# Edge sums of a graph layer: from windows of 16 destinations to pairs of 32

## The chip, the core and the metric

The kernel runs on one core of a Trainium2 chip. The engines are named as the profile names them: PE is TensorE's matmuls and PEld its weight loads, DVE is VectorE, ACT is ScalarE, POOL is GpSimd, SP is SyncE, which issues most DMAs. The metric is the time of one execution on the device in microseconds, as the median of several runs.

## The reference

Two graph attention layers over 3125 nodes and 53125 edges, and behind them a feed-forward layer of 8 experts of which each node uses two:

```python
def _gat(x, src, dst, W, a_src, a_dst, b, heads, ch, concat):
    h = (x @ W).reshape(n, heads, ch)
    es = (h * a_src).sum(-1)
    ed = (h * a_dst).sum(-1)
    e = jax.nn.leaky_relu(es[src] + ed[dst], SLOPE)
    m = jax.ops.segment_max(e, dst, num_segments=n)
    w = jnp.exp(e - m[dst])
    den = jax.ops.segment_sum(w, dst, num_segments=n)
    alpha = w / den[dst]
    msg = h[src] * alpha[:, :, None]
    out = jax.ops.segment_sum(msg, dst, num_segments=n)
    ...
h = _gat(x, src, dst, W1, a1_src, a1_dst, b1, HEADS, HID, True)      # 4 heads of 64
h = jax.nn.relu(_layernorm(h, ln_g, ln_b))
out = _gat(h, src, dst, W2, a2_src, a2_dst, b2, 1, D_OUT, False)     # 1 head of 256
```

The edges arrive sorted by destination; 50000 of them are random pairs in both directions, 3125 are loops.

## The kernel before

The destinations lie in 25 tiles of 128, a tile in 8 windows of 16. A tile is summed in one of two ways.

**Dense**, tiles 0 to 12 (`ND` = 13). The kernel counts how many edges go from each source to each destination of a tile, as one matrix of counts for each tile. A window's edges fit in three groups of 128, its *visits*. For a visit DVE makes two matrices of ones and zeros (`onehots`, L1509 and three times L1512 or one), PE multiplies them (`visit`, L1117). With the counts there, a tile's sums are a product over all 25 source tiles: ACT fills the scores (L979 in layer 1, L1058 in layer 2), DVE makes them the weights and multiplies by the counts (L1790, L1866), PE multiplies them with the rows of the source tile (L1252, L1324). One source tile of such a product is a *step*. Layer 1 has blocks of 1, 3, 3, 3 and 3 destination tiles (`B1`), so 5 x 25 = 125 steps; layer 2 has six blocks of 2 and one of 1 (`B2`), 7 x 25 = 175 steps. Counts of block b are made by visits in the steps of block b - 1 and stored for layer 2.

**By edges**, tiles 13 to 24. Two windows are a *pair* (`PAIR` = 6 groups of 128 edges, 46 pairs). For each group POOL gathers 128 source rows from memory by an indirect DMA (`gather_rows`, L748 to L755), in slots for 3 pairs in layer 1 and for 4 in layer 2 (`ROW_SLOTS`). DVE compares each edge's destination with the 16 of its window (`hits`, L1693) and makes the weights (`pair_weights1`, L1708 and L1713; `pair_weights2` in layer 2), PE multiplies weights and rows (`pair`, L1203), ACT takes the sums out (`pair_out`, L941). That is 276 gathers in each layer.

The order of the work is written out: every engine runs through the same list of steps, and tables say at which step a pair, a visit, a normalisation or a turn to the next layer's rows stands. `PAIR1` spreads the pairs over steps 28 to 112 of layer 1, `PAIR2` over 3 to 159 of layer 2. In layer 1 the blocks have 0, 12, 14, 13 and 7 pairs. Each engine executes its own list in order; semaphores are all that ties the engines together.

What else the change touches: the edges' keys are read from memory in runs of 32 (L736 on POOL, in the prologue), taken apart by DVE in two halves of 98 windows (`unpack`, nine operations each, the second at step 3), transposed by PE and taken out by ACT (`keys_out`); `row_indices` at step 10 makes from them the row numbers and destinations of the pairs (five operations of DVE). Sums of a path for other data, here zeros, are loaded by SP into `XB` and `XE` before each tile is normalised (L655 to L661), in one queue with the loads of counts (L637 to L640) and the stores of the next layer's rows (L677). POOL clears columns of the pair weights once for each layer (L762, L774).

Of the kernel before, what the change touches and what calls it, by code (L numbers as in the profile page):

```python
# [5 lines left out]
P = 128  # L6
# [21 lines left out]
GROUPS, GW = 2, NW // 2  # L28
VISITS = 3
RUN = 32  # L30
RUNS = VISITS * P // RUN
# [12 lines left out]
ND = 13  # L44
# [4 lines left out]
PAIR = 2 * VISITS  # L49
PAIRS = (NW - DW) // 2  # L50
EDGE_TILES = range(ND, NT)
PER_STEP = 3
# [4 lines left out]
W2_AT, W_STEP = 3072, VISITS * P + WIN  # L57
# [10 lines left out]
assert NW == GROUPS * GW and (ROWS * P + VISITS * P) <= PAD_ROWS * P  # L68
assert LOOP_ROWS <= ND and GW <= DW and (NW - DW) % 2 == 0
# [28 lines left out]
PAIR1 = [28 + p * 86 // PAIRS for p in range(PAIRS)]  # L98
PAIR2 = [3 + p * 160 // PAIRS for p in range(PAIRS)]
# [25 lines left out]
def plan1():  # L125
    groups = [Group(range(t0, t0 + k), True, NT * (b + 1)) for b, (t0, k) in enumerate(B1)]
    for t in range(ND, NT, 2):
        tl = range(t, min(t + 2, NT))
        groups.append(Group(tl, False, PAIR1[last_pair(tl[-1])]))
# [68 lines left out]
ROWS_AT = {1: "edge0", 3: "edge1", 5: "edge2"}  # L198
# [3 lines left out]
_a, _b = 2, 0  # L202
# [7 lines left out]
VB2 = [1] + [ROWS_OF[(j - 1) * NT + 9] for j in range(1, len(B2))]  # L210


def build(nc, x, src, dst, g_w1, g_a1s, g_a1d, g_b1, g_lng, g_lnb, g_w2, g_a2s, g_a2d, g_b2,
# [11 lines left out]
    v_windows = dram("v_windows", (len(EDGE_TILES), PER_TILE, HEADS, WIN))  # L225
# [7 lines left out]
    with ExitStack() as ctx:  # L233
# [6 lines left out]
        def sems(name, n):  # L240
# [5 lines left out]
        ring_a = sb("ring_a", [P, 6272])  # L246
        spare = sb("spare", [P, 2048])
        vbb = sb("vbb", [P, 2560 + PAIR * T1W])
        ohs = sb("ohs", [P, 4, VISITS, P], bf16)
        ohk = sb("ohk", [P, 8, KEYS], bf16)  # L250
        lo_s = sb("lo_s", [P, NW, VISITS], bf16)
        kk_s = sb("kk_s", [P, VISITS, NW])
# [33 lines left out]
        hit = sb("hit", [P, PAIR * HEADS * WIN])  # L286
# [21 lines left out]
        wb_p = sb("wb_p", [P, GROUPS])  # L308
# [11 lines left out]
        stw = sb("stw", [P, 2 * GROUPS])  # L320
        r0_i = sb("r0_i", [P, GROUPS], i32)
        r0_f = sb("r0_f", [P, GROUPS])
        rows_i = sb("rows_i", [P, GROUPS, RUNS], i32)
# [272 lines left out]
        def _(sp):  # L596
# [1443 lines left out]
```

## Time and profile before

| | us |
|---|---|
| median of 3 runs | 1554.47 |
| lowest and highest | 1553.43, 1555.88 |
| the profiled execution | 1555.21 |
| its span | 1553.3 |
| layer 1, block 0 and its wait | 101.3 to 167.7 |
| layer 1, blocks 1 to 3 | 167.7 to 548.7 |
| layer 1, block 4 | 548.7 to 648.7 |
| switch to layer 2 | 648.7 to 680.9 |
| layer 2 | 680.9 to 1061.1 |
| routing, experts, end | 1061.1 to 1553.3 |

The profile is of one execution. A stage is cut where PE's first matmul of the next one stands. In a stage the busy time of an engine is held against the length of the stage, then one looks at what the busiest engine waits for. A mean duration of a group is that of one instruction from its start to its end; matmuls are pipelined, so for PE the busy time divided by the count says what one adds.

### The profile page before, as it was taken

How to read it: one execution, taken by the hardware profiler on the slowest of the kernel's cores; microseconds unless marked ns; L12 is line 12 of the kernel's file. 1: busy time of each engine (PE TensorE's matmuls, PEld its weight loads, DVE VectorE, ACT ScalarE, POOL GpSimd, SP SyncE). 2: the span in 40 equal slices, each digit the busy share in tenths (PEclk: the TensorE clock that was granted, in tenths of full speed). 3: DMA queues.
4: the chain of work that ended last, by engine and by line, in shares of the span. 5: the costliest groups of instructions: out<-in, count | busy, mean ns of one | idle time of the engine just before them, and what ended most of it. 6: DMA issues, size and time to landing. Idle time of an engine off the chain costs nothing.

```text
span 1553.3 us, 22030 instructions
## 1 busy us (share of the span) xinstructions
PE 1290.1 (83%) x6462; PEld 991.7 (64%) x6463; DVE 868.8 (56%) x2601; ACT 726.2 (47%) x1834; POOL 761.9 (49%) x710
## 2 busy tenths in 40 slices
PE   0757799989899999758898969873699999999990
PEld 0545455546555655346677758662699999999980
DVE  6769797788799767524565646657511111111115
ACT  0347665656557666524454635531034344335330
POOL 3300778777768883047777777730422222222220
PEclk9979899999999999969999979986699999999995
DMA  7011733733643471234554554522022222121116
GB/s 224 5 42 62 196 106 95 195 95 98 166 121 104 132 223 40 97 99 117 168 173 133 182 165 135 158 79 78 11 95 95 91 95 94 34 95 37 35 32 251
DMA packets 124735, 172.93 MB, mean 111 GB/s; under 512 B 54467, under 2 KB 94458, under 8 KB 124655
## 3 DMA queue, kind: packets, MB, share of 16 engines
q0 software_dynamic: 32544, 88.53, 20.2%
q1 hardware_dynamic: 86800, 78.89, 16.1%
q10 hardware_dynamic: 5310, 4.58, 0.9%
q8 instruction: 34, 0.56, 0.1%
q14 instruction: 47, 0.38, 0.1%
HBM read 137.30 MB, written 34.64 MB: 111 GB/s over the span
## 4 chain that ended last, share of the span: by engine, by line
PE 59%; DVE 19%; DMA 8%; issue 5%; POOL 5%; ACT 4%; SPq 1%; ACTq 1%; DVEq 0%; POOLq 0%
PE bank L1370 13%; PE bank L1378 12%; PE bank L1203 11%; PE bank L1252 11%; PE bank L1324 6%; POOL arena L754 4%; DMA arena<-rows,idx_e 4%; DVE ring_a L1790 3%; DVE ohk L1512 2%; PE bank L1117 2%; PE bank L1235 1%; PE bank L1139 1%; DMA arena<-ytab 1%; DVE ohs L1509 1%; DVE st L1446 1%
## 5 line engine op out<-in xcount | busy, mean ns | idle before, releaser
L754 POOL DMA_INDIRECT arena<-rows,idx_e x462 | 502.2, 1087 | 208.0 <-issue 102.8
L1252 PE MATMUL bank<-ring_a,slots 128*65 128x384 f32 (+1 forms) x1000 | 347.8, 462 | 39.7 <-DVE ring_a L1790 35.0
L979 ACT ACTIVATE ring_a<-vbb,slots 128x384 f32<-128x384 f32 (+1 forms) x500 | 243.8, 562 | 14.2 <-DMA vbb<-v_rows 11.3
L1252 PEld LDWEIGHTS bank<-ring_a,slots 128*65 128x65 f32 x1000 | 139.5, 144 | 167.0 <-issue 100.7
L1324 PE MATMUL bank<-h2t,ring_a 128*128 128x257 f32 x650 | 180.9, 415 | 61.1 <-DVE ring_a L1866 61.0
L1203 PE MATMUL bank<-arena,ring_a 128*128 128x257 f32 (+1 forms) x924 | 225.4, 395 | 0.0
L1203 PEld LDWEIGHTS bank<-arena,ring_a 128*128 128x128 f32 x924 | 184.4, 200 | 37.9 <-issue 5.4
L1790 DVE SCALAR_TENSOR_TENSOR ring_a<-ring_a,arena 128x1536 f32<-128x1536 f32 (+1 forms) x125 | 192.7, 1542 | 19.7 <-ACT ring_a L979 14.4
L1082 ACT ACTIVATE ring_a<-bank,cols 128x128 f32<-128x128 f32 x432 | 128.6, 371 | 157.7 <-PE bank L1370 157.4
L1324 PEld LDWEIGHTS bank<-h2t,ring_a 128*128 128x128 f32 x650 | 123.8, 202 | 93.0 <-DVE ring_a L1866 77.2
L1866 DVE SCALAR_TENSOR_TENSOR ring_a<-ring_a,p,arena 128x256 f32<-128x256 f32 (+1 forms) x175 | 79.8, 464 | 135.5 <-ACT ring_a L1058 131.3
L1959 DVE TENSOR_SCALAR ring_a<-bank,cols 128x128 f32<-128x128 f32 x110 | 40.1, 406 | 174.2 <-PE bank L1353 174.2
L792 POOL DMA_INDIRECT ring_a<-xtab,gi x55 | 53.3, 969 | 165.3 <-DVE gi L1951 151.8
L754 POOL DMA_INDIRECT vbb<-rows,idx_e x90 | 107.9, 1199 | 36.7 <-issue 21.9
L1370 PEld LDWEIGHTS bank<-ring_a,arena 128*128 128x128 f32 x1056 | 123.1, 192 | 1.7
L1370 PE MATMUL bank<-ring_a,arena 128*128 128x128 f32 x1056 | 123.2, 275 | 0.0
L797 POOL DMA_INDIRECT ytab<-ring_a,si x55 | 54.3, 988 | 135.4 <-DVE ring_a L1966 135.1
L1378 PE MATMUL bank<-arena,ring_a 128*128 128x256 f32 x528 | 119.4, 379 | 0.0
L1117 PE MATMUL bank<-ohk,ohs 128*128 128x400 bf16 x312 | 106.6, 348 | 9.3 <-ACT XE L941 7.2
L1378 PEld LDWEIGHTS bank<-arena,ring_a 128*128 128x128 f32 x528 | 97.7, 190 | 11.9
L941 ACT ACTIVATE XE<-bank 32x65 f32<-32x65 f32 x184 | 39.9, 217 | 130.8 <-PE bank L1203 99.7
L1965 DVE COPY si<-vecs 128x1 int32 x54 | 8.3, 154 | 157.2 <-PE bank L1378 133.0
(276 smaller groups left out, 1727.6 us busy)
## 6 DMA issues: line engine op xcount, KB each, us to landing
counts_all<-arena SPq DMA_DIRECT2D x13, 800.0 KB, 10.2
arena<-counts_all SPq DMA_DIRECT2D x13, 800.0 KB, 6.1
arena<-in_L_ffn_W SPq DMA_DIRECT2D x8, 1024.0 KB, 7.5
arena<-rows,idx_e POOLq DMA_INDIRECT x462, 2.9
arena<-ytab SPq DMA_DIRECT2D x4, 1280.0 KB, 10.6
XB<-general_sums SPq DMA_DIRECT2D x38, 130.0 KB, 3.2
vbb<-in_L_ffn_W SPq DMA_DIRECT2D x4, 1024.0 KB, 5.1
spare<-in_L_ffn_W SPq DMA_DIRECT2D x4, 1024.0 KB, 7.7
```

Source lines behind the costliest of these rows:

```text
L754: pool.indirect_dma_start(to[:, k, 0:width], None, table, bass.IndirectOffsetOnAxis(idx_e[:, m * PAIR + k:m * PAIR + k + 1], 0)).then_inc( ...
L797: pool.indirect_dma_start(ytab, bass.IndirectOffsetOnAxis(si[:, 0:1], 0), ys, None).then_inc(s_sc, 16)
L979: ins = act.activation(S1[q % SLOTS1][:, h * k * P:(h + 1) * k * P].rearrange("p (t n) -> p t n", n=P), vb1[:, 0:k, h, :], ACT.Copy, scale ...
L1082: act.activation(hid[:, f, :], bank[HB[f // 2]][:, (f % 2) * P:(f % 2 + 1) * P], ACT.Gelu, bias=cols[:, ds(e * FC + f, 1)]).then_inc(s_hg, 1)
L1117: pe.matmul(bank_of(("window", w))[:, 0:KEYS], ohs[:, w % 4, v, :], ohk[:, u % 8, :], start=(v == 0), stop=(v == VISITS - 1)).then_inc(s_v ...
L1203: pe.matmul(sums[:, 0:width], weights_of(k), slot_of(n)[0][:, k, 0:width], start=(start and k == 0), stop=(stop and k == PAIR - 1)).then_i ...
L1252: pe.matmul(bank[h][0:CH + 1, 0:w_], slots[:, s, h * (CH + 1):(h + 1) * (CH + 1)], S1[q % SLOTS1][:, h * w_:(h + 1) * w_], start=(s == 0), ...
L1324: ins = pe.matmul(bank[(j % 2) * 2 + i][:, 0:W2T], S2[q2 % SLOTS2][:, i * P:(i + 1) * P], h2t[:, s, 0:W2T], start=(s == 0), stop=(s == NT ...
L1370: ins = pe.matmul(bank[HB[f // 2]][:, (f % 2) * P:(f % 2 + 1) * P], fw1[c][:, k, f * P:(f + 1) * P], xeT[:, k, :], start=(k == 0), stop=(k ...
L1378: ins = pe.matmul(bank[3][:, 0:D], hid[:, f, :], fw2[c][:, f, :], start=(f == 0), stop=(f == FC - 1))
L1790: v.scalar_tensor_tensor(a, a, 1.0, C1[b][:, s, 0:k * P].unsqueeze(1).broadcast_to([P, HEADS, k * P]), ALU.max, ALU.mult).then_inc(s_a, 1)
L1866: v.scalar_tensor_tensor(a, a, p2[:, s, 0:1], C2[j % 2][:, 0:k, s, :], ALU.add, ALU.mult).then_inc(s_a, 1)
```

## The change

`ND` becomes 12: tiles 0 to 11 are dense, 12 to 24 go by edges. A pair is no longer two windows of three visits but 32 destinations in a row, whose edges fit in five groups (`PAIR` = 5, `PW` = 32). There are 50 pairs, 250 gathers in each layer. Keys of the edge tiles are read and taken apart by pairs, in a second group of their own, so that row numbers and destinations come out of it directly, and `row_indices` is gone. The weights of a pair have 5 x 128 columns. The `B1` line is as before, and gives blocks of 1, 3, 3, 3 and 2 tiles; `B2` gives six blocks of 2, so 150 steps in layer 2. The pairs stand at steps 30 to 114 (0, 12, 15, 14 and 9 in the blocks) and at 3 to 135 of layer 2. The loads of `XB` and `XE` stand six steps ahead of a normalisation and not three. POOL clears the weights of layer 2 and gathers that layer's first four pairs before it reads the flag for the other path.

```diff
-ND = 13
+ND = 12
 DW = ND * PER_TILE
 B1 = ((0, 1),) + tuple((t, min(3, ND - t)) for t in range(1, ND, 3))
 B2 = tuple((t, min(2, ND - t)) for t in range(0, ND, 2))
 Q1, Q2 = len(B1) * NT, len(B2) * NT
-PAIR = 2 * VISITS
+PAIR = 5
+PW = 2 * WIN
 PAIRS = (NW - DW) // 2
...
-PAIR1 = [28 + p * 86 // PAIRS for p in range(PAIRS)]
-PAIR2 = [3 + p * 160 // PAIRS for p in range(PAIRS)]
+PAIR1 = [Q1 - 95 + p * 86 // PAIRS for p in range(PAIRS)]
+PAIR2 = [3 + p * (Q2 - 15) // PAIRS for p in range(PAIRS)]
...
-                for g, i, t in tiles_at(G1, norm_of, q, -3):
+                for g, i, t in tiles_at(G1, norm_of, q, -6):
...
-            pool.wait_ge(s_ix, 1)
+            pool.wait_ge(s_lk, 2)
             for n in range(PAIRS):
                 gather_rows(n, rows1, T1W)
+            pool.wait_ge(s_mm, Q1 * HEADS)
+            pool.wait_ge(s_pv, PAIRS * PAIR)
+            pool.memset(ring_a[:, W2_AT:W2_AT + P // PW * W_PAIR], 0.0).then_inc(s_wz, 1)
+            pool.wait_ge(s_ht, 16 * NT)
+            for n in range(PAIRS, PAIRS + ROW_SLOTS[1]):
+                gather_rows(n, rows2, T2W)
             pool.wait_ge(s_fl, 2)
             wide2 = pool.value_load(flags[0:1, 1:2], min_val=0, max_val=1)
             with pool.If(wide2 > 0):
                 general_layer(1, 1)
             pool.wait_ge(s_gen, 2)
-            pool.wait_ge(s_mm, Q1 * HEADS)
-            pool.wait_ge(s_pv, PAIRS * PAIR)
-            pool.memset(ring_a[:, W2_AT:W2_AT + PER_TILE * VISITS * P], 0.0).then_inc(s_wz, 1)
-            pool.wait_ge(s_ht, 16 * NT)
-            for n in range(PAIRS, 2 * PAIRS):
+            for n in range(PAIRS + ROW_SLOTS[1], 2 * PAIRS):
                 gather_rows(n, rows2, T2W)
...
+            def unpack_pairs():
+                v.wait_ge(s_rg[1], 16 * GROUP_R[1])
+                v.wait_ge(s_ut, 1)
+                r = slice(0, GROUP_N[1])
+                e = Gk[1][r]
+                v.tensor_scalar(u_src[r], e, 0xFFF, None, ALU.bitwise_and)
+                link(v.tensor_scalar(u_dst[r], e, 12, None, ALU.logical_shift_right))
+                v.tensor_copy(f_src[r], u_src[r])
+                link(v.tensor_scalar(f_pdl[r], u_dst[r], wb_p[r, 1:2], None, ALU.subtract))
+                v.sem_inc(s_un, 1)
...
             def pair_weights1(p):
...
+                o = hits(p, HEADS)
                 g, s_in, there = slot_of(p)
                 v.wait_ge(s_in, there)
                 v.wait_ge(s_ve[t % 2], 16 * ((t - ND) // 2 + 1))
                 after(v, s_pv, (p - 1) * PAIR)
-                o = hits(p, HEADS)
-                w, m = W1x[p % 2], HEADS * WIN
...
-                for q in range(2):
-                    ins = v.scalar_tensor_tensor(w[:, q], w[:, q], 1.0, o[:, q].rearrange("p v (h d) -> p v h d", h=HEADS), ALU.max, ALU.mult)
-                ins.then_inc(s_pw, 1)
+                w, m = W1[p % 2], HEADS * PW
+                link(v.tensor_tensor(w.rearrange("p e (h d) -> p e h d", h=HEADS),
+                                     g[:, :, W1T:T1W].unsqueeze(3).broadcast_to([P, PAIR, HEADS, PW]),
+                                     ve1[t % 2][:, k * m:(k + 1) * m].rearrange("p (h d) -> p h d", h=HEADS).unsqueeze(1).broadcast_to([P, PAIR, HEADS, PW]),
+                                     ALU.mult))
+                v.scalar_tensor_tensor(w, w, 1.0, o, ALU.max, ALU.mult).then_inc(s_pw, 1)
```

The pair weights on DVE, in block 1 of layer 1. Before (a row is a line of the kernel, an operation and its tiles; `x2` says twice in a row):

```order
L1790 SCALAR_TENSOR_TENSOR ring_a<-ring_a,arena 128x1536
L1693 TENSOR_TENSOR hit<-iota_w,dst_e 128x384
L1708 TENSOR_TENSOR ring_a<-arena,vbb 128x2x12x16
L1713 SCALAR_TENSOR_TENSOR ring_a<-ring_a,hit 128x12x16 x2
L1509 TENSOR_TENSOR ohs<-iota_b,lo_s 128x384
L1512 TENSOR_SCALAR ohk<-iota_k,kk_s 128x400 x3
```

The same place after:

```order
L1805 SCALAR_TENSOR_TENSOR ring_a<-ring_a,arena 128x1536
L1710 TENSOR_TENSOR hit<-iota_w,dst_e 128x640
L1726 TENSOR_TENSOR ring_a<-arena,vbb 128x640
L1730 SCALAR_TENSOR_TENSOR ring_a<-ring_a,hit 128x640
L1543 TENSOR_TENSOR ohs<-iota_b,lo_s 128x384
```

The operations stand where they stood, one fewer and wider. Next, SP's queue at the end of layer 1, from the last block's sums on. Before:

```order
L677 DMA rows<-h2t 128x258 x5
L640 DMA arena<-counts_all 128x3200 x2
L673 DMA vbb<-in_L_ffn_W 128x2x1024
L677 DMA rows<-h2t 128x258
L658 DMA XB<-general_sums 128x260
L677 DMA rows<-h2t 128x258
L658 DMA XB<-general_sums 128x260 x2
L677 DMA rows<-h2t 128x258 x3
L680 DMA spare<-in_L_ffn_W 128x8x256
```

After:

```order
L673 DMA rows<-h2t 128x258 x2
L654 DMA XB<-general_sums 128x260
L673 DMA rows<-h2t 128x258
L654 DMA XB<-general_sums 128x260
L636 DMA arena<-counts_all 128x3200 x2
L669 DMA vbb<-in_L_ffn_W 128x2x1024
L673 DMA rows<-h2t 128x258 x4
L676 DMA spare<-in_L_ffn_W 128x8x256
```

Both loads of the last block's `XB` moved ahead of the loads of the counts of layer 2's second block; before, three of them stood behind these. The third place is POOL's list from the end of layer 1's gathers to layer 2's (`vbb` and `arena` hold the slots). Before, behind the reading of the flag (L768), whose branch ends at L769:

```order
L740 REGISTER_ALU
L740 COMPARE_AND_BRANCH
L769 UNCONDITIONAL_BRANCH
L774 MEMSET ring_a 128x3072
L754 DMA arena<-rows,idx_e 128x258 x276
```

After:

```order
L750 DMA arena<-rows,idx_e 128x264 x10
L765 MEMSET ring_a 128x2560
L750 DMA arena<-rows,idx_e 128x258 x20
L770 TENSOR_LOAD flags
L770 ISA x2
L771 COMPARE_AND_BRANCH
```

The clearing and 20 of the gathers moved ahead of the reading of the flag.

## Rows read from the trace of the kernel before

**Rows 1.** stages: length; PE, PEld, DVE, ACT, POOL busy; clock; DMA share, GB/s

```profile
101.30:167.70 66.40, 43.54 (x278) 33.78 (x278) 58.40 (x163) 44.56 (x132) 9.30 (x8) 0.86 0.32 101
167.70:548.70 381.00, 363.71 (x1402) 211.99 (x1403) 322.37 (x698) 243.54 (x596) 294.09 (x239) 0.97 0.47 128
548.70:648.70 100.00, 93.92 (x336) 51.31 (x335) 67.81 (x126) 64.94 (x153) 41.11 (x31) 0.97 0.37 105
648.70:680.90 32.20, 9.83 (x43) 6.62 (x41) 11.60 (x54) 8.81 (x22) 3.22 (x2) 0.66 0.32 111
680.90:1061.10 380.20, 320.90 (x1392) 265.12 (x1392) 214.19 (x856) 178.10 (x395) 265.01 (x276) 0.90 0.49 143
```

**Rows 2.** windows of POOL, layer 1's gathers and layer 2's

```profile
156.20:599.00 442.80, 344.50 (x276) 0.96 0.49 136
680.30:1029.70 349.40, 265.58 (x276) 0.92 0.52 153
```

**Rows 3.** timeline of DVE in block 0: start us, us, engine, line, operation, tiles

```profile
109.03 0.35 DVE L1495 TENSOR_SCALAR h2t<-h2t 98x384 int32<-98x384 int32 x1
...
112.27 0.56 DVE L1503 TENSOR_TENSOR h2t<-h2t 98x384 f32<-98x384 f32 x1
...
129.17 0.44 DVE L1685 SCALAR_TENSOR_TENSOR idx_e<-spare,lo_s 128x276 int32<-128x276 f32 x1
```

**Rows 4.** groups by line and shape, DVE: count | busy us, mean ns

```profile
L1933 DVE TENSOR_TENSOR arena<-iota_w,pa 128x480 f32<-128x480 f32 x10 | 13.6, 1362 | 0.0
...
L1931 DVE TENSOR_TENSOR h2t<-iota_w,pb 128x640 f32<-128x640 f32 x10 | 8.1, 814 | 0.0
```

**Rows 5.** chain that ended last, blocks 3 and 4: start, us, what

```profile
546.21 2.63 PE bank L1203 x12
548.84 2.58 PE bank L1252 x8
...
647.65 8.23 DMA XB<-general_sums
...
671.24 1.12 PE bank L1235 x4
677.52 2.66 POOL ring_a L774
```

**Rows 6.** DVE by line and shape, blocks 1 to 3; last: idle before

```profile
L1790 DVE SCALAR_TENSOR_TENSOR ring_a<-ring_a,arena 128x1536 f32<-128x1536 f32 x77 | 135.0, 1753 | 12.9 <-ACT ring_a L979 8.3 <-ACT arena L845 2.7 <-DVE vpe L1453 1.1
L1512 DVE TENSOR_SCALAR ohk<-iota_k,kk_s 128x400 bf16<-128x400 f16 x213 | 61.2, 343 | 0.8 <-PE bank L1117 0.8
L1509 DVE TENSOR_TENSOR ohs<-iota_b,lo_s 128x384 bf16<-128x384 bf16 x71 | 39.1, 551 | 0.0
L1713 DVE SCALAR_TENSOR_TENSOR ring_a<-ring_a,hit 128x192 f32<-128x192 f32 x80 | 25.1, 355 | 1.4
...
L1708 DVE TENSOR_TENSOR ring_a<-arena,vbb 128x384 f32<-128x384 f32 x27 | 14.9, 553 | 0.0
```

**Rows 7.** chain that ended last, end of layer 2

```profile
1028.73 3.97 DMA arena<-rows,idx_e
...
1041.45 4.43 PE bank L1203 x12
```

**Rows 8.** groups of PE behind layer 2's last pair; last: idle before

```profile
L1324 PE MATMUL bank<-h2t,ring_a 128*128 128x257 f32 x30 | 11.1, 492 | 2.4 <-DVE ring_a L1866 2.4
```

**Rows 9.** timeline of DVE in block 1

```profile
172.12 1.75 DVE L1790 SCALAR_TENSOR_TENSOR ring_a<-ring_a,arena 128x1536 f32<-128x1536 f32 x1
173.79 0.55 DVE L1693 TENSOR_TENSOR hit<-iota_w,dst_e 128x384 f32<-128x384 f32 x1
...
176.55 1.75 DVE L1790 SCALAR_TENSOR_TENSOR ring_a<-ring_a,arena 128x1536 f32<-128x1536 f32 x1
```

**Rows 10.** timeline of POOL at the same time

```profile
173.15 1.53 POOL L754 DMA_INDIRECT arena<-rows,idx_e  x1 [0.30 <-issue]
...
177.57 1.55 POOL L754 DMA_INDIRECT vbb<-rows,idx_e  x1 [0.30 <-issue]
```

More of the change, by code:

```diff
@@ L48 @@
 Q1, Q2 = len(B1) * NT, len(B2) * NT
-PAIR = 2 * VISITS
+PAIR = 5
+PW = 2 * WIN
 PAIRS = (NW - DW) // 2
 EDGE_TILES = range(ND, NT)
+GROUP_N, GROUP_V = (DW, PAIRS), (VISITS, PAIR)
+GROUP_R = tuple(n * P // RUN for n in GROUP_V)
 PER_STEP = 3
@@ L196 @@
         _b += 1
-ROWS_AT = {1: "edge0", 3: "edge1", 5: "edge2"}
+ROWS_AT = {1 + 2 * _k: f"edge{_k}" for _k in range((len(EDGE_TILES) + 3) // 4)}
 for _j in range(1, len(B2)):
@@ L209 @@
         _b += 1
-VB2 = [1] + [ROWS_OF[(j - 1) * NT + 9] for j in range(1, len(B2))]
+VB2 = [B1[0][1]] + [ROWS_OF[(j - 1) * NT + 9] for j in range(1, len(B2))]
 def build(nc, x, src, dst, g_w1, g_a1s, g_a1d, g_b1, g_lng, g_lnb, g_w2, g_a2s, g_a2d, g_b2,
@@ L1096, in _ @@
             pe.wait_ge(s_F, 1)
-            for g in range(GROUPS):
+            for g, (first, step) in enumerate(((0, 1), (DW, 2))):
+                n = GROUP_N[g]
                 for e in range(2):
-                    ins = pe.matmul(bank[4][0:GW, 2 * g + e:2 * g + e + 1], F[:, g * GW + e:g * GW + e + GW], ones[:, 0:1], start=True, stop=True)
+                    at = first + e * step
+                    ins = pe.matmul(bank[4][0:n, 2 * g + e:2 * g + e + 1], F[:, at:at + (n - 1) * step + 1:step], ones[:, 0:1], start=True, stop=True)
             ins.then_inc(s_st, 1)
@@ L1147, in _ @@
                         visit(*FIRST_VISITS[u], u)
+            for u in range(2 * (NT + 2 - 13), N_FIRST):
+                visit(*FIRST_VISITS[u], u)
             def extremes(layer, heads):
@@ L1195, in _ @@
             pe.wait_ge(s_ex, 1)
-            for h in range(HEADS):
-                ins = pe.matmul(bank[7][:, h * P:(h + 1) * P], v1[:, 0, h:h + 1].broadcast_to([P, P]), ident[:, :], start=True, stop=True)
-            ins.then_inc(s_vb, 1)
+            for t in range(B1[0][1]):
+                after(pe, s_vbs, t)
+                for h in range(HEADS):
+                    ins = pe.matmul(bank[7][:, h * P:(h + 1) * P], v1[:, t, h:h + 1].broadcast_to([P, P]), ident[:, :], start=True, stop=True)
+                ins.then_inc(s_vb, 1)
             pe.transpose(bank[6][0:NT * HEADS, 0:P], v1[:, :, :].rearrange("p t h -> p (t h)"), ident[:, :]).then_inc(s_vT, 1)
@@ L1519, in _ @@
                 if n == 8:
-                    unpack(0)
+                    unpack()
                 if 13 <= n < 13 + N_FIRST // 2:
@@ L1531, in _ @@
                     v.tensor_copy(ed1[:, t, :], ps[:, D + HEADS:D + 2 * HEADS]).then_inc(s_HE, 1)
+            for u in range(2 * (NT + 3 - 13), N_FIRST):
+                onehots(*FIRST_VISITS[u], u)
             v.wait_ge(s_HS, NT)
```

209 lines of the change are left out of this document (100 added, 109 removed).

## Prediction

> **What bounds the kernel now.** I read the busy time by stage first [rows 1], because the share over the whole run mixes stages with different limits. Prologue, routing, experts and tail hold nothing that the change touches, so the argument lies in four places: block 0, the other blocks of layer 1, the switch between the layers, and layer 2. Block 0 (first row) is bound by VectorE: 58.4 of 66.4 us busy, TensorE only 43.5. Blocks 1 to 3 (second row) are bound by TensorE, 363.7 of 381.0 us, with VectorE at 322.4 behind it. Block 4 (third row) is bound by TensorE too, 93.9 of 100.0. The switch (fourth row) is a chain of short steps in which no engine is a third busy or much more. Layer 2 (fifth row) has TensorE at 320.9 of 380.2, but there the gathers set the pace: GpSimd issues one every 349.4 / 276 = 1.266 us from the first to the last [rows 2]; 0.962 of it is the gather and 0.305 the issue between two of them. In layer 1 the same 276 gathers take 442.8 us [rows 2], since it often waits for a slot and is lengthened beside VectorE; there it is not the limit.
>
> **The change part by part.** The sum is made against the profiled execution, 1555.2 us, which stands 0.7 us above the median.
>
> Block 0. The nine operations of the second unpack run from 109.03 to 112.83, and five more make the row indices, the last of them 0.44 us [rows 3]. Nine become four on 640 columns, each between the 0.35 of the narrow ones [rows 3] and the 0.814 of a TENSOR_TENSOR of 640 [rows 4]; nearest are the narrow ones of one input, so about 2 us in the place of 3.9, and the five (some 2 us) are gone. VectorE sets the end here, so **-4** (-2 to -5). The 8 further run gathers of the prologue are issued long before anybody reads them, and cost nothing.
>
> Blocks 1 to 3. They hold 39 pairs before (steps 28 to 99) and 41 after. On TensorE a pair costs 12 matmuls, 2.63 us [rows 5]; ten cost 2.19. So 39 x 0.44 less, and two pairs more: -17.2 + 4.4 = -12.8 us. VectorE gets dearer. Before, a pair is two TENSOR_TENSOR of 384, 0.553 each, and two operations of 192, 0.355 each: 1.82 us [rows 6]. After, it is two TENSOR_TENSOR of 640, 0.814 each [rows 4], and one SCALAR_TENSOR_TENSOR of 640, which lies between 0.355 for 192 and 1.753 for 1536 [rows 6]: by the line through both, 0.355 + 448 x 1.398/1344 = 0.82. Together 2.45 us, 0.63 more. That is 41 x 2.45 - 39 x 1.82 = +29.5 us; against it tile 12's 24 visits are gone, 24 x 0.343 and 8 x 0.551 [rows 6] = -12.6. VectorE goes from 322.4 to about 339 us, TensorE from 363.7 to 351. TensorE stays ahead on paper, by so little that stalls will eat part of the 12.8. I take **-10** (-16, if waits of TensorE on VectorE vanish as well, to +8, if VectorE becomes the limit).
>
> Block 4 has two tiles in the place of three. A step of eight matmuls of 384 columns is 2.58 us [rows 5]; at 256 columns two thirds of it: 25 x 0.86 = -21.5. It gets nine pairs for seven, 9 x 2.19 - 7 x 2.63 = +1.3. The gathers for these pairs, which this block waits for now, come earlier, since there are 26 fewer of them. VectorE goes down as well (weights of 1024 for 1536 columns, by the line above 1.22 for 1.75, 25 x 0.53 = -13, against 9 x 2.45 - 7 x 1.82 = +9 for the pairs). I take **-20** (-15 to -23).
>
> The end of layer 1. The load of the last sums takes 8.23 us from 647.65 [rows 5], and lies open: the last step ended at 648.7, and the norms can't begin before it has landed. After, both last loads stand ahead of the counts of block 1, at norm minus six steps, and are there in time. What is left is the copy of the block's sums out of the banks, which I put at 2 us: of the 7.2 us behind the last step, 5 go. The block also has one tile less to normalise; three take from 655.9 to 672.4, where the last turn ends [rows 5]; a third of it is 5 us, but tile 24's work falls into the same stretch. Together **-7** (-3 to -10). GpSimd now clears the weight columns before it waits for the flags, and issues 20 gathers before it reads them. The clearing, 2.66 us from 677.52 [rows 5], stands right ahead of the first gather today; the last row of layer 2's table leaves TensorE at 672.4, and is in memory at about 676.4, if its way there takes the 4 us in which a gather's rows land [rows 7] (an estimate). So layer 2's gathers start **-4** earlier (0 to -4.5; 0 if the table and not the clearing comes last).
>
> Layer 2. 26 gathers fewer at 1.266 us: **-33**. TensorE has less as well (25 steps of one tile and 52 matmuls of pairs are gone), and VectorE's four pair operations of 160 for 96 columns are cheap, so the gathers stay the limit. But slots get shorter in time: four pairs of slots cover 4 x 5 x 1.266 = 25.3 us after, 30.4 before. The last gather of before is issued at 1028.73 and its pair runs on TensorE from 1041.45 for 4.43 us [rows 7]: 17 us from gather to free slot, which fits in 25.3. Where TensorE is late it will not, and I add **+4** (0 to 12).
>
> The end of layer 2 gets longer. After the last pair 15 steps of one tile follow now, 30 matmuls of 0.37 us [rows 8]; after the change 14 steps of two tiles, 56 matmuls: 26 x 0.37 = 9.6 us more, of which the 2.4 us that TensorE waits for weights there [rows 8] may hide some. Then two tiles are normalised and not one. **+8** (+3 to +12).
>
> A rule is to be weighed here. Gathers in layer 1 that run beside the weights of a dense step are longer: the one at 177.57 takes 1.55 us, and ends 0.82 us after the weights that began at 176.55 [rows 9, 10]. The one at 173.15 takes 1.53, and ends 0.81 us after the weights that began at 172.12, though a pair's hits began at 173.79 behind them [rows 9, 10]. So the pair's operations lengthen no gather that I see. The Trainium skill, "SBUF — State Buffer", section "Who interferes with whom", says that a VectorE operation with two inputs in SBUF contends with a GpSimd instruction that reads SBUF; by that the wider pair operations would hold GpSimd back as the weights do. The rows of the weights agree with it, those of the pair don't; the sum goes by the rows, and the rule's own result is rival two.
>
> The sum: -4 - 10 - 20 - 7 - 4 - 33 + 4 + 8 = **-66**. 1555.2 - 66 = 1489 for a profiled execution, and 0.7 below it for the median: **1488 us**.
>
> **The rivals.** One: VectorE becomes the limit of blocks 1 to 3. For it: 339 us busy, and a queue of fixed order, in which it also stands waiting for gathers and for TensorE; against it: its idle time of 381.0 - 322.4 = 58.6 us is three times what it gets on top. The blocks then gain nothing or lose 8: 1506 us.
>
> Two: the pair operations lengthen gathers. 50 x 0.63 = 32 us more on GpSimd in layer 1, at most. It has 26 x (0.305 + 1.25) = 40 us less to do there, so only waits in block 4 remain as they are: 1494 us.
>
> Three: layer 2 is no longer paced by gathers, since slots come free too late or half-speed stretches of TensorE (granted clock 0.90 there [rows 1]) hold it. Of the 33 us some 15 are left: 1506 us.
>
> Four, slower: operations of 640 columns with inputs repeated by a stride of zero run like the slow TENSOR_TENSOR of 480 columns, 1.362 us [rows 4], and not like that of 640. A pair then costs 3 x 1.362 x 640/480 = 5.45 us. Layer 1 from block 1 on has VectorE busy 322.4 + 67.8 = 390.2 now; without the old pairs (46 x 1.82 = 84) and the 26 us that go otherwise 280 are left, and 50 x 5.45 makes 553, against a stage of 481. That is +72, and with the -36 of the other places 1591 us. It decides from 4.7 us a pair on, where 280 + 50 x 4.7 = 481 + 36. Against it: today's pair operations are of that form, and take 0.55 for 384.
>
> That the change doesn't do what its words say holds for one phrase: the first 25 steps of layer 1 are still those of one tile, in the order of both. So there are five blocks, of 1, 3, 3, 3 and 2 tiles, and no gain from a dropped block is in the sum.
>
> **How the numbers follow.** The forecast 0.63, rival one 0.17, two 0.06, three 0.09, four 0.05. A measurement of this kernel tells about 0.2%, 3 us, from no change. All but rival four are faster by far: 0.95; of rival four I leave 0.01 within 3 us and 0.04 beyond: same 0.01, slower 0.04. The forecast's own terms reach from some 1466 to 1500 (not all ends at once), rivals one to three end at 1494 to 1506 with a few us around them. The range 1464 to 1512 leaves out rival four and the outermost ends, some 0.15 to 0.2.
>
> **What would show it.** Per pair in layer 1 three VectorE operations of 0.8 us each: at 1.3 or more, rival four. Blocks 1 to 3 at 365 to 375 us with TensorE at least 94% busy; if VectorE is busier than TensorE and TensorE waits for it, rival one. Mean duration of a gather in layer 1 near 1.25: at 1.35 or more, rival two. In layer 2 one gather every 1.27 us with few waits for a pair: long waits there are rival three. The gap between the last step of layer 1 and the first gather of layer 2 should fall from 32 to about 20 us, and the stretch from the last gather's issue to the end of layer 2 rise from 32 to about 40. The forecast is wrong if block 4 doesn't fall to some 80 us, or if VectorE's queue turns the dearer pair into waits of TensorE.

## The result, and the profile after

The changed kernel takes 1508.26 us in the median of 8 runs (1503.17 to 1509.22), where the kernel before took 1555.18 beside it: a ratio of 0.9687 (95% interval 0.9667 to 0.9707). It is faster by 47 us; 66 had been forecast, 1488, with 1464 to 1512 as the range, so the time lies inside it, near its upper end. The profiled execution took 1514.68, six above the median, so single stages of it are read with some us of play. Three runs below leave layer 1 as it is here (the two on the switch and the one on layer 2's gathers): in them blocks 1 to 3 took 388.7 to 389.3 us and block 4 89.1 to 90.9.

The stages after, in the columns of [rows 1] (block 0, blocks 1 to 3, block 4, the switch, layer 2):

```profile
102.20:163.80 61.60, 40.82 (x283) 30.78 (x283) 54.89 (x153) 44.85 (x131) 8.42 (x8) 0.94 0.34 110
163.80:551.00 387.20, 350.73 (x1320) 198.26 (x1321) 352.67 (x638) 241.36 (x597) 281.01 (x210) 0.96 0.45 119
551.00:644.30 93.30, 80.11 (x344) 56.12 (x344) 65.36 (x128) 55.89 (x160) 42.86 (x34) 0.88 0.34 96
644.30:668.80 24.50, 9.64 (x33) 6.24 (x33) 11.05 (x54) 8.34 (x22) 6.50 (x6) 0.64 0.41 147
668.80:1015.40 346.60, 296.24 (x1284) 243.27 (x1284) 219.36 (x839) 189.31 (x392) 240.35 (x246) 0.91 0.49 144
```

In blocks 1 to 3, VectorE (the third busy time) went from 322.4 to 352.7 us and is now as busy as TensorE, 350.7; the stage got longer, 387.2 for 381.0. And the gathers of both layers, as in [rows 2]:

```profile
153.20:606.40 453.20, 332.29 (x250) 0.95 0.45 123
663.30:983.80 320.50, 244.62 (x250) 0.91 0.53 154
```

Layer 2 has 26 gathers less and 28.9 us less between the first and the last. Layer 1 has 26 less as well, and they take 10 us *longer*: a gather costs 332.3 / 250 = 1.33 us there, 1.25 before.

| | forecast | before | after | moved |
|---|---|---|---|---|
| block 0, to the first step of block 1 | -4 | 66.4 | 61.6 | -4.8 |
| blocks 1 to 3 | -10 | 381.0 | 387.2 | +6.2 |
| block 4 | -20 | 100.0 | 93.3 | -6.7 |
| last step to layer 2's first gather | -11 | 31.6 | 19.0 | -12.6 |
| first to last gather of layer 2 | -29 | 349.4 | 320.5 | -28.9 |
| last gather to the first step of routing | +8 | 40.7 | 44.9 | +4.2 |

The last step of layer 1 is the end of the third row of stages, the first step of routing the first VectorE operation behind the logits (1070.43 before, 1028.75 after). The rows sum to -42.6, block 0 began 0.9 later, and the span fell by 41.6. So the loss against the forecast lies in layer 1: 16 us in blocks 1 to 3 and 13 in block 4, or 18 and 10 by the three runs. Of the 34 us forecast for block 0 and the blocks of layer 1, 5 came; what makes the kernel faster is mostly the switch and layer 2.

The prices of the pair's operations are those of the prediction. VectorE by line and shape, blocks 1 to 3, as in [rows 6]:

```profile
L1546 DVE TENSOR_SCALAR ohk<-iota_k,kk_s 128x400 bf16<-128x400 f16 x189 | 61.9, 382 | 0.0
L1730 DVE SCALAR_TENSOR_TENSOR ring_a<-ring_a,hit 128x640 f32<-128x640 f32 x42 | 34.7, 826 | 1.4
L1543 DVE TENSOR_TENSOR ohs<-iota_b,lo_s 128x384 bf16<-128x384 bf16 x63 | 34.7, 550 | 0.0
L1710 DVE TENSOR_TENSOR hit<-iota_w,dst_e 128x640 f32<-128x640 f32 x42 | 34.2, 815 | 0.0
L1726 DVE TENSOR_TENSOR ring_a<-arena,vbb 128x640 f32<-128x640 f32 x28 | 22.9, 818 | 3.7 <-DMA arena<-rows,idx_e 3.5
```

0.826 and 0.815 us stand where 0.82 and 0.814 were forecast. The first row is the surprise: 24 visits less, and the operation that they share takes 61.9 us in sum as before (61.2), since one takes 0.382 us for 0.343.

### The profile page after: what moved, and what is told of

It is laid out like the page before. It is cut to its first block, busy times and chain, and to the rows that moved or that the text cites. A ratio compares the mean times of both kernels' runs of the same rounds, so it can differ in the third digit from the quotient of the medians.

```text
span 1511.7 us, 21472 instructions
## 1 busy us (share of the span) xinstructions
PE 1237.8 (82%) x6284; PEld 959.3 (63%) x6285; DVE 900.3 (60%) x2528; ACT 727.1 (48%) x1841; POOL 734.6 (49%) x666
## 4 chain that ended last, share of the span: by engine, by line
PE 58%; DVE 22%; DMA 8%; issue 5%; ACT 3%; POOL 2%; SPq 1%; ACTq 0%; DVEq 0%; POOLq 0%
PE bank L1381 13%; PE bank L1389 12%; PE bank L1263 10%; PE bank L1214 10%; PE bank L1335 5%; DMA arena<-rows,idx_e 4%; DVE ring_a L1805 4%; DVE ohk L1546 3%; POOL arena L750 2%; PE bank L1123 2%; DVE ohs L1543 2%; DVE st L1468 1%; PE bank L1146 1%; PE bank L1246 1%; DMA arena<-ytab 1%
## 5 line engine op out<-in xcount | busy, mean ns | idle before, releaser
L750 POOL DMA_INDIRECT arena<-rows,idx_e x420 | 467.7, 1114 | 236.8 <-issue 92.9
L1263 PE MATMUL bank<-ring_a,slots 128*65 128x384 f32 (+2 forms) x1000 | 326.7, 443 | 64.3 <-DVE ring_a L1805 58.8
L982 ACT ACTIVATE ring_a<-vbb,slots 128x384 f32<-128x384 f32 (+2 forms) x500 | 233.2, 541 | 11.5 <-DMA vbb<-v_rows 9.6
L1214 PE MATMUL bank<-arena,ring_a 128*128 128x257 f32 (+1 forms) x840 | 211.7, 402 | 0.1
L1335 PE MATMUL bank<-h2t,ring_a 128*128 128x257 f32 x600 | 166.9, 412 | 50.4 <-DVE ring_a L1880 49.6
L1214 PEld LDWEIGHTS bank<-arena,ring_a 128*128 128x128 f32 x840 | 170.9, 204 | 37.5 <-issue 5.7
L1805 DVE SCALAR_TENSOR_TENSOR ring_a<-ring_a,arena 128x1536 f32<-128x1536 f32 (+2 forms) x125 | 179.1, 1434 | 11.1 <-ACT ring_a L982 8.8
L1335 PEld LDWEIGHTS bank<-h2t,ring_a 128*128 128x128 f32 x600 | 113.6, 201 | 80.4 <-DVE ring_a L1880 65.0
L1880 DVE SCALAR_TENSOR_TENSOR ring_a<-ring_a,p,arena 128x256 f32<-128x256 f32 x150 | 71.3, 482 | 104.7 <-ACT ring_a L1062 101.2
L1389 PEld LDWEIGHTS bank<-arena,ring_a 128*128 128x128 f32 x528 | 97.7, 190 | 11.9
L1123 PE MATMUL bank<-ohk,ohs 128*128 128x400 bf16 x288 | 96.7, 343 | 9.0 <-ACT XE L943 4.2
```

What stands on the lines that cost most here:

```text
L750: pool.indirect_dma_start(to[:, k, 0:width], None, table, bass.IndirectOffsetOnAxis(idx_e[:, m * PAIR + k:m * PAIR + k + 1], 0)).then_inc( ...
L982: ins = act.activation(S1[q % SLOTS1][:, h * k * P:(h + 1) * k * P].rearrange("p (t n) -> p t n", n=P), vb1[:, 0:k, h, :], ACT.Copy, scale ...
L1123: pe.matmul(bank_of(("window", w))[:, 0:KEYS], ohs[:, w % 4, v, :], ohk[:, u % 8, :], start=(v == 0), stop=(v == VISITS - 1)).then_inc(s_v ...
L1214: pe.matmul(sums[:, 0:width], weights_of(k), slot_of(n)[0][:, k, 0:width], start=(start and k == 0), stop=(stop and k == PAIR - 1)).then_i ...
L1263: pe.matmul(bank[h][0:CH + 1, 0:w_], slots[:, s, h * (CH + 1):(h + 1) * (CH + 1)], S1[q % SLOTS1][:, h * w_:(h + 1) * w_], start=(s == 0), ...
L1335: ins = pe.matmul(bank[(j % 2) * 2 + i][:, 0:W2T], S2[q2 % SLOTS2][:, i * P:(i + 1) * P], h2t[:, s, 0:W2T], start=(s == 0), stop=(s == NT ...
```

## The experiments

Ratios are to the kernel before, run beside each kernel on the same chip. Two theories were held against each other for layer 1. A: VectorE, whose pairs got dearer, sets the length of blocks 1 to 3. B: the gathers do, since they got longer and three slots of five gathers cover less time than three of six.

**VectorE's work taken away and added.** The hits were left out, so that every edge counted for all 32 destinations:

```diff
-                o = hits(p, HEADS)
+                o = hit[:, :].rearrange("p (e m) -> p e m", e=PAIR)
+                if p == 0:
+                    link(v.memset(hit[:, :], 1.0))
+                after(v, s_pw, p)
```

> The hits of layer 1's pairs are left out (the mask is all ones, set once), so each pair costs VectorE 0.82 us less; nothing else changes. Theory A (VectorE's queue sets the length of blocks 1 to 3, busy 352.7 of 387.2 us): 42 pairs x 0.82 = 34 us less work there; blocks 1 to 3 fall to what TensorE needs, 351 busy plus some 15 of waits, so to about 366, and block 4 by a few us since gathers find their slots free earlier; the whole at about 1480 to 1487. Theory B (the gathers set it, since they take 1.33 us for 1.25 and three slots of five cover less time): blocks 1 to 3 stay within 5 us of 387, the whole at 1503 or more.

1486.17 us (0.9549 of before, 0.9528 to 0.9570). Then they were computed twice:

```diff
-                v.tensor_tensor(o.rearrange("p (e k d) -> p e k d", e=PAIR, k=copies),
+                ins = v.tensor_tensor(o.rearrange("p (e k d) -> p e k d", e=PAIR, k=copies),
...
+                if copies > 1:
+                    link(ins)
+                    v.tensor_tensor(o.rearrange("p (e k d) -> p e k d", e=PAIR, k=copies),
...
```

> The hits of layer 1's pairs are computed twice, one after the other: about 0.85 us more for VectorE in each pair. Theory A: blocks 1 to 3 grow by nearly all of 42 x 0.85 = 36 us, to 415 to 423; the whole at 1540 to 1555. Theory B: the extra work falls into VectorE's waits for gathers, blocks 1 to 3 grow by less than 15 us, the whole stays below 1525.

1524.26 us (0.9784, 0.9756 to 0.9811). Blocks 1 to 3 and block 4 without hits, then blocks 1 to 3 with hits twice:

```profile
164.70:538.80 374.10, 347.18 (x1320) 197.46 (x1321) 322.36 (x597) 241.50 (x598) 278.22 (x211) 0.97 0.47 124
538.80:624.20 85.40, 77.95 (x344) 55.08 (x344) 59.91 (x120) 55.90 (x161) 36.61 (x33) 0.93 0.37 103
```

```profile
164.00:573.50 409.50, 357.99 (x1320) 199.14 (x1320) 386.01 (x680) 242.01 (x598) 277.37 (x210) 0.95 0.43 113
```

VectorE's busy time moved by -30.3 and by +33.3 us, the blocks by -13.1 and by +22.3. So a us more of VectorE costs about two thirds of a us in these blocks, and a us taken away gives back less than half; against the 389 us of the three runs it is 0.6 and 0.5. Both blocks came out between the numbers of A and of B (374 us, where A had 366 and B 382 or more; 409.5, where A had 415 or more and B less than 402). Of the whole times, the first lies in A's range and the second just in B's. Without hits the mean gather is shorter too, 1.293 us, so that run takes a little more away than VectorE's time. VectorE is one of two limits that lie close together. With hits twice VectorE stands idle for 23.5 us of 409.5, and TensorE waits for it; without hits TensorE is busy for 347 of 374.

**The gathers of layer 1 taken away**, the fifth of each pair from the fourth pair on, whose slot keeps old rows:

```diff
...
-                for k in range(PAIR):
+                for k in range(PAIR - 1 if ROW_SLOTS[0] <= n < PAIRS else PAIR):
```

> From the fourth pair of layer 1 on the fifth gather of each pair is left out (old rows stand in the slot); VectorE and TensorE do the same work. Theory A: blocks 1 to 3 fall by less than 6 us; block 4, in which VectorE waits 13 us for gathers, falls by about that. The whole at 1488 to 1500. Theory B: blocks 1 to 3 fall by 15 to 20 us as well, the whole at 1470 to 1480.

1491.88 us (0.9591, 0.9569 to 0.9613). Its blocks 1 to 3, and block 4:

```profile
163.40:542.90 379.50, 349.28 (x1320) 198.21 (x1320) 346.93 (x638) 241.13 (x597) 241.33 (x172) 0.97 0.41 109
542.90:626.30 83.40, 76.81 (x344) 54.40 (x344) 65.02 (x128) 55.85 (x160) 30.48 (x24) 0.94 0.31 88
```

Blocks 1 to 3 lose 7.7 us (9.5 against the three runs), block 4 loses 9.9 (6 to 7.5), and is now 3 us above the forecast. So block 4 was waiting for gathers, and blocks 1 to 3 less: theory A was nearer, and the whole lies in its range, but its "less than 6" was passed.

**What a further operation of the pair's last form does to gathers.**

```diff
...
                 o = hits(p, HEADS)
+                link(v.scalar_tensor_tensor(o, o, 1.0, o, ALU.max, ALU.mult))
```

> In place of the second computing of the hits, one further SCALAR_TENSOR_TENSOR of 640 columns on the mask alone, of the same price (0.83 us). If only VectorE's time counts, the same as with hits computed twice, within 4 us, and the mean gather of layer 1 as there. If that form holds gathers up (a gather beside it took 1.21 us for 0.95 to 1.03), the mean gather of layer 1 is longer by 0.05 us or more than with hits computed twice, and the time may be some 5 to 10 us longer still.

1530.38 us (0.9832, 0.9811 to 0.9854), 6 us above hits twice. But layer 1's mean gather is 1.322 us, against 1.309 with hits twice; in the changed kernel and the three runs with its layer 1 it lies between 1.310 and 1.329. So the 0.05 us did not come. It has one dependent step more in each pair than its neighbour, which makes up an unknown part of the 6 us. As a test of the gathers' price this one is inconclusive.

**Pairs further apart.**

```diff
-PAIR1 = [Q1 - 95 + p * 86 // PAIRS for p in range(PAIRS)]
+PAIR1 = [Q1 - 95 + p * 91 // PAIRS for p in range(PAIRS)]
```

> The pairs of layer 1 are spread over steps 30 to 119 and not 30 to 114: 11, 14, 14 and 11 in the blocks for 12, 15, 14 and 9. If blocks 1 to 3 are held by VectorE and TensorE about alike, two pairs less there take off 2 x 3 = 6 us and block 4, where VectorE and TensorE have 13 and more us to spare, grows by 0 to 4: 1503 to 1508. If block 4 is held by the gathers' order, it grows by as much as the others lose or more, since the last pair now stands 5 steps later: 1508 to 1515.

1501.15 us (0.9648, 0.9632 to 0.9663), 7 below the change. Blocks 1 to 3 and block 4:

```profile
163.80:534.40 370.60, 342.42 (x1299) 193.68 (x1300) 345.37 (x626) 238.77 (x585) 264.83 (x198) 0.97 0.44 115
534.40:634.20 99.80, 82.58 (x356) 57.49 (x357) 69.81 (x131) 57.76 (x169) 60.72 (x46) 0.93 0.45 122
```

That is 2 us below the range for two limits that lie close together, and the sizes are others than expected. Blocks 1 to 3 fall by 16.6 us and not by 6, though VectorE has only 7.3 us less to do there and TensorE 8.3; block 4 takes back 6.5, and 5.4 us go at the switch, whose first gather comes 24.4 us after the last step. So about half of the 16.6 us is waiting that went. A likely reason is how the pairs lie between the other work, since a pair moved by a step can make the other engine wait or not; the run moves two pairs out of these blocks as well, so it does not show this reason alone. The last 5.4 us were then tried alone, with the pairs as in this run and tile 24 normalised five steps earlier (the changed kernel sets the norm of this single tile eight steps further behind its last pair than it does for two tiles):

```diff
...
-        groups.append(Group(tl, False, PAIR1[last_pair(tl[-1])] + 8 * (2 - len(tl))))
+        groups.append(Group(tl, False, PAIR1[last_pair(tl[-1])] + 3 * (2 - len(tl))))
```

> As the run with the pairs spread to step 119, and tile 24, whose last pair stands there, is normalised five steps earlier (its norm at step 125, where the changed kernel has it, and not at 130). There the stretch from the last step to the first gather of layer 2 was 24.4 us, with the change 19.0. If tile 24's late norm is what cost the 5 us, it falls to 19 to 20 here, and the whole to 1494 to 1498. If the turns at the end are late for another reason, no difference: 1500 to 1503.

1499.98 us (0.9632, 0.9608 to 0.9657); the first gather came 20.9 us after the last step. The stretch is shorter by 3.5 us, where 4 to 5 had been expected, the median by 1 and not by 3 or more, and the intervals of the two lie on each other. Which of them is better stays open; both beat the changed kernel.

**The two edits at the switch, each undone.** First the lead of the loads:

```diff
-                for g, i, t in tiles_at(G1, norm_of, q, -6):
+                for g, i, t in tiles_at(G1, norm_of, q, -3):
```

> The lead of the loads of XB and XE is three steps again and not six; all else as changed. By the prediction's step the load of the last block's sums then stands behind the loads of counts again and lies open: from the last step of layer 1 to the first gather of layer 2 it is 19 us with the change, 22 to 25 here; the whole 3 to 6 us more, 1511 to 1514. If tile 24's work or the turns hide it anyway, no difference of 2 us or more.

1512.56 us (0.9715, 0.9700 to 0.9730), 4 more than with the change; from the last step to the first gather it is 24.6 us and not 19.0. Then GpSimd's list:

```diff
-            pool.wait_ge(s_mm, Q1 * HEADS)
-            pool.wait_ge(s_pv, PAIRS * PAIR)
-            pool.memset(ring_a[:, W2_AT:W2_AT + P // PW * W_PAIR], 0.0).then_inc(s_wz, 1)
-            pool.wait_ge(s_ht, 16 * NT)
-            for n in range(PAIRS, PAIRS + ROW_SLOTS[1]):
-                gather_rows(n, rows2, T2W)
             pool.wait_ge(s_fl, 2)
...
             pool.wait_ge(s_gen, 2)
-            for n in range(PAIRS + ROW_SLOTS[1], 2 * PAIRS):
+            pool.wait_ge(s_mm, Q1 * HEADS)
+            pool.wait_ge(s_pv, PAIRS * PAIR)
+            pool.memset(ring_a[:, W2_AT:W2_AT + P // PW * W_PAIR], 0.0).then_inc(s_wz, 1)
+            pool.wait_ge(s_ht, 16 * NT)
+            for n in range(PAIRS, 2 * PAIRS):
                 gather_rows(n, rows2, T2W)
```

> GpSimd's list at the switch is as before: first the flag of layer 2, then the clearing of the weights (2560 columns, some 2.2 us), then all gathers; all else as changed. By the prediction's step the first gather comes 4 us later than with the change, 23 us and not 19 after the last step of layer 1; since TensorE's first step of layer 2 comes at 24.5 either way, layer 2 then lasts until 4 us later, the whole 1511 to 1514. If the flag itself comes later than the table (it waits for VectorE's tables and ScalarE), up to 8 us.

1514.19 us (0.9721, 0.9703 to 0.9738). The chain that ended last, in this kernel, then in the changed one (start us, us, what):

```profile
664.18 0.17 DVE flags L1596
...
665.30 2.23 POOL ring_a L770
...
667.68 0.95 POOL arena L750
```

```profile
660.39 0.39 ACT h2t L967
660.80 2.25 DMA rows<-h2t
663.05 0.26 issue
663.31 0.95 POOL arena L750
```

With the old list the gathers wait for the flag, and the clearing behind it is on the path; with the new one the first gather follows the last row of the table by 0.26 us. That is worth 4.4 us of start (23.4 against 19.0 after the last step), and 6 of the time. For both edits the interval of the ratio overlaps a little with that of the change, so it is the stretches that show what each is worth, more than the whole times.

**The gathers of layer 2 taken away**, the fifth of each pair from the fifth pair on:

```diff
...
-                for k in range(PAIR):
+                for k in range(PAIR - 1 if n >= PAIRS + ROW_SLOTS[1] else PAIR):
```

> From the fifth pair of layer 2 on the fifth gather of each pair is left out (old rows stand in the slot); TensorE, VectorE and ScalarE do the same work. If the gathers set the pace of layer 2 (one each 1.28 us from the first to the last), 46 x 1.28 = 59 us less of them; TensorE is busy for 296 of 347 us, so the stage (343 to 347) falls to some 305 to 315, and the whole to 1468 to 1480. If layer 2 is held by slots, TensorE or VectorE instead, the stage falls by less than 10 us.

1466.56 us (0.9428, 0.9411 to 0.9445). Layer 2:

```profile
669.00:975.80 306.80, 277.22 (x1284) 233.15 (x1284) 218.33 (x839) 189.43 (x392) 194.42 (x200) 0.97 0.49 142
```

It falls from 346.6 (342 to 345 in the other runs with the same list of layer 2) to 306.8, as expected if gathers set its pace; TensorE is now busy for 277 of 307 us.

**Four blocks of three**, what the change's words say:

```diff
-B1 = ((0, 1),) + tuple((t, min(3, ND - t)) for t in range(1, ND, 3))
+B1 = tuple((t, min(3, ND - t)) for t in range(0, ND, 3))
...
-PAIR1 = [Q1 - 95 + p * 86 // PAIRS for p in range(PAIRS)]
+PAIR1 = [28 + p * 62 // PAIRS for p in range(PAIRS)]
...
-USES = [("window", w) for w in windows_of(0)]
+USES = [("window", w) for t in range(B1[0][1]) for w in windows_of(t)]
...
-        C2 = [arena_u[:, a:a + 6400].rearrange("p (t h n) -> p t h n", t=2, h=NT) for a in (9600, 0)]
+        C2 = [arena_u[:, a:a + 6400].rearrange("p (t h n) -> p t h n", t=2, h=NT) for a in (0, 9600)]
```

> What the words of the change say and its code doesn't do: layer 1 in four blocks of three tiles, 100 steps, no first block of one tile. 48 visits more stand ahead of the first step, the pairs stand at steps 28 to 88 (18, 20 and 12 in blocks 1 to 3), since the table that they gather from is stored in block 0. The weights of dense steps cost VectorE the same in sum (100 x 1.75 against 25 x 0.69 + 75 x 1.75 + 25 x 1.22 us); 48 visits, 25 us of VectorE, go ahead of the first step, where VectorE is idle for some 25 of 62 us. Theory A (VectorE and TensorE about alike in layer 1): from the first step to the last 542 us become 500 to 525, the first step comes 5 to 15 us later: the whole 1485 to 1505. If the pairs, now 38 in 50 steps, hold the blocks up as those of 1 to 3 do already, 1505 to 1530.

1553.89 us (0.9986, 0.9965 to 1.0008), as slow as the kernel before and above both ranges. It is a sketch: where the counts of layer 2 lie in the arena is altered with it, and its sums are not the reference's, for a reason that stays open; operations and transfers are those of such a plan. What VectorE waits for in its blocks 1 to 3 (the engine and line waited for, us in total, times, longest):

```profile
DVE ring_a L1726 <- DMA arena<-rows,idx_e: 39.2, 14, 5.6
DVE ring_a L1726 <- DMA vbb<-rows,idx_e: 12.9, 6, 4.4
```

The first gather comes at 201.1, and not at 153.2, since the table is stored in block 0, and block 0 has three tiles' work now. All 250 gathers then stand behind it and take 435.9 us, and blocks 1 to 3 wait for them: from the first step to the last it is 559.2 us, 17 more than with the change. The first step itself comes at 126.4, and not at 102.2, since 48 visits more stand ahead of it; that is 24 us, where 5 to 15 had been expected. So the short first block pays for itself twice: the steps begin early, and so do the gathers.

## Why the prediction was right and wrong

**What held.** Block 0 (-4, measured -4.8). The switch (-11, measured -12.6): undone alone, the lead with which the loads of the last sums are issued costs 5.6 us and GpSimd's list 4.4. If the two add up, which no run shows, 2.6 are left for the tile less. The price of a pair on VectorE, 2.45 us: held to 1%.

**What came by luck.** Layer 2's gathers (-33 + 4, measured -28.9): the number is right, but the +4 was put for slots that come free too late, and in the changed kernel no gather of layer 2 behind the first waits longer than 0.31 us. The 4 us are the gather itself, 0.978 us (244.62 / 250) for 0.962 before. TensorE's 351 us in blocks 1 to 3 (350.7): the sum took off the pairs' 12.8 us alone and left out the 24 matmuls of tile 12's visits, which are gone too (L1117 x215 before, L1123 x191 after). With each moment in which matmuls overlap counted once, the pairs take 12.3 us less and the visits 4.1, and the dense steps take 3.5 more, for which no term stood either. And that the whole came within 2 us of rival one's 1506 is luck in part: its blocks 1 to 3 came, but block 4, which it left as forecast, missed too.

**What failed: blocks 1 to 3, forecast -10, measured +6.** The step was "TensorE stays ahead on paper, by so little that stalls will eat part of the 12.8". They ate all of it and more. Here rival one happened, at its worse end. TensorE's waits for the weights of the dense steps in these blocks, before and after (us in total, times, longest):

```profile
PE bank L1252 <- DVE ring_a L1790: 14.4, 4, 9.2
```

```profile
PE bank L1263 <- DVE ring_a L1805: 32.4, 16, 8.4
```

First, VectorE had 352.7 us to do and not 339. The pairs cost it +34 (69.3 to 103.2 us by the groups) where +29.5 was put; and of the 12.6 us that tile 12's visits should have freed only 3.7 came, since the visits that are left got longer. The operation on 400 columns takes 0.33 us where no gather runs as it starts, before and after; where one does, it took 0.36 in the mean before and takes 0.42 now, at most 0.52 in both, and no run shows why it grew. Second, and more: the sum added up busy times and took the greater. TensorE's idle time in these blocks grew from 381.0 - 363.7 = 17.3 us to 387.2 - 350.7 = 36.5. Two engines that feed each other step by step, at 91% each, in a fixed order, don't hide in each other; the two runs on the hits give the exchange rate, and the run with pairs further apart shows these blocks 16.6 us shorter with 7 to 8 us less of work on either engine.

**What failed: block 4, forecast -20, measured -6.7.** The step was "the gathers for these pairs, which this block waits for now, come earlier, since there are 26 fewer of them". The last gather of layer 1 ended at 606.4, and at 599.0 before. GpSimd's gathers of layer 1, by the slot that they fill, before and then after (count | busy us, mean ns | idle before, and what ended it):

```profile
L754 POOL DMA_INDIRECT arena<-rows,idx_e x186 | 236.6, 1272 | 124.1 <-DMA rows<-slots 62.6 <-issue 42.0 <-PE bank L1203 19.5
L754 POOL DMA_INDIRECT vbb<-rows,idx_e x90 | 107.9, 1199 | 36.7 <-issue 21.9 <-PE bank L1203 14.7
```

```profile
L750 POOL DMA_INDIRECT arena<-rows,idx_e x170 | 223.1, 1312 | 144.2 <-DMA rows<-slots 58.6 <-PE bank L1214 49.7 <-issue 36.0
L750 POOL DMA_INDIRECT vbb<-rows,idx_e x80 | 109.2, 1365 | 35.1 <-issue 18.0 <-PE bank L1214 17.2
```

Its idle time that ended with TensorE freeing a slot went from 34.2 to 66.9 us. Some 20 of each are the 0.3 us between two gathers; of waits over 1 us it had 14.3 before and 46.1 after, 43.5 of them in blocks 1 to 3. So the gathers of a pair start when its slot is free, which the steps decide, and 26 fewer of them only make GpSimd wait longer there; with the fifth gather left out too, its waits over 1 us are 100.8. The list also sets the pairs two steps later (30 to 114 for 28 to 112). In block 4 GpSimd gathers almost without a stop until 606.4, and VectorE waits for it, 13.0 us after and 10.8 before. Without the fifth gather block 4 took 83.4 us, without hits 85.4, against the 80 forecast.

The second term that failed in block 4 is TensorE's work, forecast at -20.2 us: 93.9 became 80.1, -13.8, and 80.0 to 80.4 in the three runs, so this is no play of one execution. Its idle time rose as well, from 6.1 to 13.2. The granted clock of the block (TensorE's clock as a share of its full speed) is 0.88, where it was 0.97 before: TensorE had the lower of its two levels, 1.2 of 2.4 GHz, at 548.8 to 555.6, 579.5 to 589.8 and 613.7 to 620.5, and before only at 567.2 to 574.0. Each of these stretches begins while TensorE waits: from 546.2 to 551.0, 577.4 to 584.3 and 610.5 to 614.7, and before from 564.9 to 568.6. The timeline of TensorE after the change, a step and a pair (whose last 1.3 us lie behind the stretch) at the lower level and then at the higher:

```profile
584.28 3.68 PE L1263 MATMUL bank<-ring_a,slots 128*65 128x256 f32 x8 [6.87 <-DVE ring_a L1805]
587.75 3.36 PE L1214 MATMUL bank<-arena,ring_a 128*128 128x260 f32 x10
590.95 1.89 PE L1263 MATMUL bank<-ring_a,slots 128*65 128x256 f32 x8
...
594.62 2.35 PE L1214 MATMUL bank<-arena,ring_a 128*128 128x260 f32 x10
```

So a wait in this block costs twice, once as idle time and once as slower matmuls behind it. Without the fifth gather TensorE's clock was 0.94 and its work 76.8 us. The forecast was nearly right on VectorE's work (67.8 became 65.4, -4 had been put) and right on the price of a step at the higher clock (1.73 us in the chain at 639.96, 1.72 had been put), and wrong on when the rows come and on what the waits do to TensorE's clock.

**The rule on the port.** The prediction said that the pair's operations lengthen no gather. The narrow ones before did so by little: 29 gathers that met in their first 0.95 us the narrow SCALAR_TENSOR_TENSOR and the visits' operations, and no weights, took 1.03 us in the mean. The wide SCALAR_TENSOR_TENSOR does: 36 gathers that met it and the operation ahead of it, and no weights, took 1.20. Four that met the operation ahead of it alone, a TENSOR_TENSOR, took 0.95. VectorE, then GpSimd, in block 1 after the change:

```profile
193.94 0.81 DVE L1726 TENSOR_TENSOR ring_a<-vbb 128x640 f32<-128x640 f32 x1
194.79 0.83 DVE L1730 SCALAR_TENSOR_TENSOR ring_a<-ring_a,hit 128x640 f32<-128x640 f32 x1
```

```profile
194.41 1.17 POOL L750 DMA_INDIRECT arena<-rows,idx_e  x1 [0.30 <-PE bank L1214]
```

The gather takes 1.17 us for the 0.95 of an undisturbed one, and ends where the operation ends (195.58 and 195.62). This agrees with the Trainium skill, "SBUF — State Buffer", section "Who interferes with whom", that a VectorE operation with two inputs in SBUF contends with a GpSimd instruction that reads SBUF, over a port that one of them holds alone. It goes against the prediction's reading of the narrow rows, on which the sum went. Rival two's mechanism was thus there, at 0.08 us in the mean gather (0.06 to 0.08 with the three runs), 20 us of GpSimd in all, out of the 32 that it named; part of the 0.08 comes from gathers beside the weights. What it cost in time can't be told from block 4's other causes.

**What was mis-sized: the end of layer 2, forecast +8, measured +4.2.** The 14 steps of two tiles cost nothing that can be seen: from the last gather to the last step it is 31.4 us before and 31.6 after. The 4 us lie behind the last step (9.3 us before, 13.4 after), where the second tile is normalised. The 0.37 us of a matmul there was the price of one stretch with waits in it, not that of the work: after the change eight of them took 1.73 us, 0.22 each, in the chain at 993.13.

## What to carry to other kernels

Where two engines that feed each other come out within a few per cent of one another, don't take the greater busy time as the length: ask what a us more on either costs; here it was some two thirds of a us. A transfer that waits for free slots comes when its consumer is done, so fewer transfers don't come earlier when the consumer got slower. A wait of TensorE can cost more than its length, as in block 4, so look at the granted clock of a stage beside its busy time. A stage with one pacemaker, as layer 2 with its gathers, was forecast from its row to a few per cent, though the +4 in it had another cause.

## What the runs showed that had not been expected

An operation of VectorE may be held up by a gather as well as hold one up. Three of the visits' operations on 400 columns, in the timeline of VectorE after the change, first while GpSimd waited for a slot (175.06 to 189.24), then while gathers ran:

```profile
186.51 0.79 DVE L1546 TENSOR_SCALAR ohk<-iota_k,kk_s 128x400 bf16<-128x400 f16 x3
...
196.00 0.99 DVE L1546 TENSOR_SCALAR ohk<-iota_k,kk_s 128x400 bf16<-128x400 f16 x3
...
199.04 1.03 DVE L1546 TENSOR_SCALAR ohk<-iota_k,kk_s 128x400 bf16<-128x400 f16 x3
```

They take 0.2 us longer. Over blocks 1 to 3 one takes 0.33 us when no gather runs as it starts, and 0.42 in the mean when one does. And spreading the pairs over five steps more took 16.6 us from blocks 1 to 3, of which the busy times of the two pairs that moved out explain about half.
